# The four taps of one convolution move from TensorE to VectorE

**Trace summary.** The page is one execution under the profiler, slowest core; times in us unless marked ns, Lnnn a source line. Parts: engine busy times, 40 slices in busy tenths (PEclk is TensorE's granted clock), DMA queues, the critical chain, the costliest instruction groups (busy, mean ns, idle before and its releaser), DMA issues. The chain is left out here.

```text
span 435.3 us, 9255 instructions
## 1 busy us (share of the span) xinstructions
PE 399.8 (92%) x2646; PEld 324.7 (75%) x2646; DVE 337.1 (77%) x1183; ACT 267.7 (62%) x555; POOL 229.8 (53%) x268
## 2 busy tenths in 40 slices
PE   0899999999987778999999999999599999999995
PEld 0676778787765667888898888888477778778773
DVE  5899898888976664868677696957669988898863
ACT  3564666556665374777685958687346665665562
POOL 2465656666671345637282736445136665656552
PEclk9999999999998997999999999999989999999999
DMA  7500000000000000000000000000000000000001
GB/s 198 161 4 2 0 2 0 0 0 0 0 1 2 1 0 2 2 2 1 2 0 0 0 0 0 0 0 2 2 0 0 28 24 0 24 24 24 0 26 48
DMA packets 14569, 6.31 MB, mean 14 GB/s; under 512 B 4984, under 2 KB 14416, under 8 KB 14544
## 3 DMA queue, kind: packets, MB, share of 16 engines
q1 hardware_dynamic: 13440, 5.60, 4.7%
q10 hardware_dynamic: 1104, 0.41, 0.3%
HBM read 3.92 MB, written 2.10 MB: 14 GB/s over the span
## 5 line engine op out<-in xcount | busy, mean ns | idle before, releaser
L371 POOL TENSOR_TENSOR ffn_hl<-ffn_h,ffn_hh 128x512 fp32r<-128x512 f32 x78 | 100.8, 1293 | 76.7 <-ACT ffn_hh L420 76.5
L414 ACT ACTIVATE ffn_sil<-bank 128x512 f32<-128x512 f32 x80 | 47.8, 598 | 82.5 <-PE bank L77 82.5
L420 ACT ACTIVATE ffn_hh<-ffn_h 128x512 fp32r<-128x512 f32 x80 | 50.2, 627 | 7.1 <-DVE ffn_h L485 4.6
L477 DVE TENSOR_TENSOR ffn_pr<-ffn_sil,bank 128x512 f32<-128x512 f32 x64 | 43.3, 676 | 6.0 <-ACT ffn_sil L414 5.9
L485 DVE TENSOR_TENSOR ffn_h<-ffn_pr,bank 128x512 f32<-128x512 f32 x64 | 43.6, 681 | 3.2 <-PE bank L644 0.4
L1329 ACT ACTIVATE m_XB<-m_xdt 32x128 f32<-32x128 f32 x128 | 39.3, 307 | 1.6
L1190 POOL TENSOR_TENSOR m_rstd<-m_ve,const 128x4 f32<-128x4 f32 x8 | 8.3, 1036 | 58.1 <-DVE m_ve L1491 58.1
L75 PE MATMUL bank<-ffn_hh,wd_hi 128*128 128x512 f32 x80 | 36.4, 455 | 2.3 <-POOL ffn_hl L371 2.3
L75 PE MATMUL bank<-ffn_xh,wg_hi 128*128 128x512 f32 x80 | 33.3, 417 | 4.1 <-DVEq L494 3.3
L77 PE MATMUL bank<-ffn_xh,wg_lo 128*128 128x512 f32 x80 | 32.3, 404 | 0.0
L76 PE MATMUL bank<-ffn_xl,wg_hi 128*128 128x512 f32 x80 | 32.3, 404 | 0.0
(11 more groups left out here) (240 smaller groups left out, 1141.5 us busy)
## 6 DMA issues: line engine op xcount, KB each, us to landing
X<-L_attn_u SPq DMA_DIRECT2D x8, 256.0 KB, 4.4
out<-X SPq DMA_DIRECT2D x8, 256.0 KB, 2.3
const<-constants SPq DMA_DIRECT2D x1, 414.0 KB
wg_in<-L_ffn_routed_w SPq DMA_DIRECT2D x1, 256.0 KB, 5.8
wd_in<-L_ffn_routed_w ACTq DMA_DIRECT2D x1, 256.0 KB, 6.7
wu_in<-L_ffn_routed_w SPq DMA_DIRECT2D x1, 256.0 KB, 6.7
wo_rows<-L_attn_W_out SPq DMA_DIRECT2D x1, 128.0 KB
rbc<-L_attn_W_in SPq DMA_DIRECT2D x5, 8.0 KB
```

The lines of the kernel that those rows point to most:

```text
L371: pool.tensor_tensor(hl[c][:, :], h[c][:, :], hh[c][:, :], ALU.subtract).then_inc(hl_ready, 1)
L414: act.activation(sil[b][:, :], PG[b][:, :], ACT.Silu).then_inc(sil_ready, 1)
L420: act.activation(hh[c][:, :], h[c][:, :], ACT.Copy).then_inc(hh_ready, 1)
L477: dve.tensor_tensor(out[:, :], sil[b][:, :], PU[b][:, :], ALU.mult).then_inc(prod_ready, 1)
```

**Timings so far.**

| what | value |
|---|---|
| time, median of 3 runs | 438.28 us |
| time of the profiled execution; its span | 437.1 us; 435.3 us |
| steady Mamba steps | about 170 to 290 us of the span |
| busy in the span: TensorE, VectorE, ScalarE, GpSimd | 92%, 77%, 62%, 53% |
| one 128x512 matmul of x's convolution, page's mean | 0.40 us, overlapping the next |
| ScalarE, 128x512 from a bank (m_Eg), median | 598 ns |
| m_xdec, shortest and median of 8 | 689 and 1478 ns |
| granted TensorE clock, 170 to 290 us | 1.00 of full speed |

**Reference program.**

```python
zxbcdt = jnp.einsum('bld,ed->ble', u, W_in)
z, xBC, dt = ...                      # 128, 128 + 16 + 16 and 8 columns
dt = jax.nn.softplus(dt + dt_bias)
xBC = silu(conv(xBC, conv_w, taps=4, causal, one filter per channel) + conv_b)
x, Bm, Cm = ...                       # 128, 16 and 16 columns
y = _ssd(xh * dt[..., None], A * dt, Bm, Cm, CHUNK) + xh * Dskip[None, None, :, None]
y = jnp.concatenate([y, z], axis=-1)
y = (y - mu) / jnp.sqrt(var + 1e-05) * ln_w + ln_b
return jnp.einsum('ble,de->bld', y, W_out)
```

**Change tried.** x is projected with three matmuls instead of twelve, a step ahead (`project`). ScalarE copies the bank to xp (`x_copy`), VectorE makes the four taps from shifted views of xp (`tap`: one product, then three multiply-adds into xv), and ScalarE takes Silu of xv into one of two buffers xc (`x_out`, now for sequence s + 1). ScalarE's copies of x (`spread_x`) stand in two halves around `bc_out`. VectorE's `xdt_product` and TensorE's `xc_turn` come earlier in the step. Ahead of the loop the weights of x are no longer multiplied by taps: one transpose and 128 columns of high and low part in place of four and 512 (not shown).

```diff
-        xc, Cc, Bc = sb("xc", [P, L]), sb("Cc", [NC, L]), sb("Bc", [STATE, L])
+        xp, xv = sb("xp", [P, PAD + L]), sb("xv", [P, L])
+        xc = [sb(f"xc{p}", [P, L]) for p in range(2)]
+        Cc, Bc = sb("Cc", [NC, L]), sb("Bc", [STATE, L])
...
-            def x_out(s):
-                now(act, x_ready, s)
-                before(act, y_ready, s)
-                act.activation(xc[:, :], PX[:, :], ACT.Silu, bias=R["cb_x"][:, 0:1]).then_inc(xc_ready, 1)
+            def x_copy(s):
+                now(act, xp_ready, s)
+                before(act, conv_ready, s)
+                act.activation(xp[:, PAD:], PX[:, :], ACT.Copy).then_inc(xp_copied, 1)
+            def x_out(s, p):
+                now(act, conv_ready, s)
+                act.wait_ge(y_ready, s)
+                act.activation(xc[p][:, :], xv[:, :], ACT.Silu, bias=R["cb_x"][:, 0:1]).then_inc(xc_ready, 1)
...
             weights.scalar_rate(act)
+            x_copy(0)
             dt_exp(0)
-            x_out(0)
+            x_out(0, 0)
...
-            def spread_x(s):
-                now(act, xdt_ready, s)
-                before(act, y_ready, s)
-                for c in range(BLOCKS):
+            def spread_x(s, chunks):
+                if chunks[0] == 0:
+                    now(act, xdt_ready, s)
+                    before(act, y_ready, s)
+                for c in chunks:
                     for b in range(BLOCKS):
                         dst, src = spread_block(c, b)
                         i = act.activation(dst, src, ACT.Copy)
-                i.then_inc(xb_ready, 1)
+                if chunks[-1] == BLOCKS - 1:
+                    i.then_inc(xb_ready, 1)
...
+                    x_copy(1)
                     dt_exp(1)
                     act.wait_ge(xb_cleared, 1)
-                    spread_x(0)
+                    spread_x(0, range(BLOCKS))
                     exps(0)
+                    x_out(1, 1)
                     norm.scaled(act, 2, 0)
...
                 exps(s)
                 if not last:
+                    x_copy(s + 1)
                     dt_exp(s + 1)
-                x_out(s)
                 y_copy(s - 1)
+                spread_x(s, range(2))
                 bc_out(s)
-                spread_x(s)
+                spread_x(s, range(2, BLOCKS))
                 if not last:
+                    x_out(s + 1, 1 - p)
                     norm.scaled(act, s + 2, p)
...
+            def tap(s, k):
+                if k == 0:
+                    now(dve, xp_copied, s)
+                    before(dve, xc_ready, s)
+                    i = dve.tensor_scalar(xv[:, :], xp[:, 0:L], R["cw_x"][:, 0:1], None, ALU.mult)
+                else:
+                    dve.wait_ge(own_tap, s * PAD + k)
+                    i = dve.scalar_tensor_tensor(xv[:, :], xp[:, k:k + L], R["cw_x"][:, k:k + 1], xv[:, :], ALU.mult, ALU.add)
+                i.then_inc(conv_ready if k == PAD else own_tap, 1)
...
-            for line in (g.plus_two, g.inverse, g.ratio, g.square):
-                link(line())
+            dve.wait_ge(pads_cleared, 1)
+            for line, k in zip((g.plus_two, g.inverse, g.ratio, g.square), range(TAPS)):
+                g.own.mark(line())
+                tap(0, k)
+                g.own.ready()
...
                 def time_lines():
+                    tap(s + 1, 0)
                     apart(g.plus_two(), norm.moments, [0])
...
                     apart(g.term(1), norm.variance)
-                    apart(g.term(0), None)
+                    apart(g.term(0), tap, s + 1, 1)
                     apart(g.softplus(), None)
                     g.decay()
                     g.own.close()
+                    tap(s + 1, 2)
...
                     time_lines()
+                    tap(1, 3)
                     finish()
...
+                    xdt_product(s, p)
                     time_lines()
                 else:
+                    xdt_product(s, p)
...
                     residual(s - 1)
-                xdt_product(s, p)
                 if ahead:
                     block_decays(s + 1)
+                    tap(s + 1, 3)
                 xdec_product(s, p)
...
-            def conv(out, w, p, done, taps=range(TAPS)):
+            def project(s, p):
+                before(pe, xc_ready, s)
+                split_mm(pe, PX[:, :], R["wx_hi"][:, :], R["wx_lo"][:, :], xh[p][:, PAD:], xl[p][:, PAD:], True, True)\
+                    .then_inc(xp_ready, 1)
+            def conv(p, taps=range(TAPS)):
                 for k in taps:
-                    i = split_mm(pe, out, R[f"{w}_hi"][:, tile(k)], R[f"{w}_lo"][:, tile(k)], xh[p][:, k:k + L],
+                    i = split_mm(pe, PBC[:, :], R["wbc_hi"][:, tile(k)], R["wbc_lo"][:, tile(k)], xh[p][:, k:k + L],
                                  xl[p][:, k:k + L], k == 0, k == TAPS - 1)
                 if k == TAPS - 1:
-                    i.then_inc(done, 1)
+                    i.then_inc(bc_ready, 1)
...
-            conv(PX[:, :], "wx", 0, x_ready)
+            project(0, 0)
             sums(0)
...
+                if not last:
+                    now(pe, xp_copied, s + 1)
                 now(pe, cb_ready, s)
...
-                    groups(0)
                     times(1, 1)
+                    project(1, 1)
+                    groups(0, False)
...
-                conv(PX[:, :], "wx", p, x_ready)
+                if not last:
+                    project(s + 1, 1 - p)
                 now(pe, e1_ready, s)
                 y_turn(s - 1)
+                now(pe, e0_ready, s)
+                xc_turn(s, p)
                 before(pe, yo_ready, s)
-                conv(PBC[:, :], "wbc", p, bc_ready, range(TAPS - 1))
+                conv(p, range(TAPS - 1))
                 output(s - 1)
-                conv(PBC[:, :], "wbc", p, bc_ready, [TAPS - 1])
-                now(pe, e0_ready, s)
-                xc_turn(s)
+                conv(p, [TAPS - 1])
                 if not last:
                     sums(s + 1)
                 z_and_output(s, p, [0, 1])
-                groups(s)
+                groups(s, last)
```

More of the change, by code:

```diff
@@ L878, in __init__ @@
         W = TAPS * P
-        for name, n in (("wz", P + D), ("wx", W), ("wbc", W)):
+        for name, n in (("wz", P + D), ("wx", P), ("wbc", W)):
             sb(f"{name}_hi", [P, n], F32R)
@@ L892, in __init__ @@
         self.rz, self.rx, self.rbc, self.rdt = tmp("rz", [P, D]), tmp("rx", [P, D]), tmp("rbc", [P, D]), tmp("rdt", [HEADS, D])
-        self.cw_x, self.cw_bc = tmp("cw_x", [P, TAPS]), tmp("cw_bc", [P, TAPS])
-        self.tx, self.tbc = tmp("tx", [P, TAPS, D]), tmp("tbc", [P, TAPS, D])
+        sb("cw_x", [P, TAPS])
+        self.cw_bc = tmp("cw_bc", [P, TAPS])
+        self.tbc = tmp("tbc", [P, TAPS, D])
         self.wo_rows, self.wo_raw, self.wo, self.wo_z = (
@@ L900, in __init__ @@
             tmp("alog", [P, HEADS]), tmp("dskip", [P, HEADS]), tmp("dcol", [P, 1]), tmp("dcol8", [P, HEADS]))
-        (self.cleared, self.rows_in, self.small, self.own_skip, self.dt_turned, self.dt_high, self.dt_split, self.x_turned,
-         self.bc_turned, self.wo_turned, self.x_high, self.bc_high, self.z_high, self.raw_ready, self.wo_ready,
-         self.mean_ready, self.wo_z_ready, self.z_turned, self.rate_exp, self.weights_ready, self.rate_ready,
+        (self.cleared, self.rows_in, self.small, self.own_skip, self.turned, self.high_parts, self.dt_split, self.raw_ready,
+         self.wo_ready, self.mean_ready, self.wo_z_ready, self.z_turned, self.rate_exp, self.weights_ready, self.rate_ready,
          self.conv_split, self.taps_ready, self.centred) = sems(
-            "cleared rows_in small own_skip dt_turned dt_high dt_split x_turned bc_turned wo_turned x_high bc_high z_high "
+            "cleared rows_in small own_skip turned high_parts dt_split "
             "raw_ready wo_ready mean_ready wo_z_ready z_turned rate_exp weights_ready rate_ready conv_split taps_ready centred")
@@ L929, in sync @@
                  (self.rx[:, :], W_in[HALF:2 * HALF, :]), (self.rdt[:, :], W_in[DT0:DT0 + HEADS, :]),
-                 (self.cw_x[:, :], conv_w[0:HALF, 0, :]), (R["cb_x"][:, :], col(conv_b[0:HALF]))]
+                 (R["cw_x"][:, :], conv_w[0:HALF, 0, :]), (R["cb_x"][:, :], col(conv_b[0:HALF]))]
         for r in range(BLOCKS + 1):
@@ L953, in taps @@
         for t in range(TAPS):
-            engine.tensor_scalar(self.tx[:, t, :], self.rx[:, :], self.cw_x[:, t:t + 1], None, ALU.mult)
             i = engine.tensor_scalar(self.tbc[:, t, :], self.rbc[:, :], self.cw_bc[:, t:t + 1], None, ALU.mult)
@@ L975, in scalar_dt @@
     def scalar_dt(self, act):
-        act.wait_ge(self.dt_turned, 1)
-        act.activation(self.R["wdt_parts"][:, 0:HEADS], self.dt_bank[:, 0:HEADS], ACT.Copy).then_inc(self.dt_high, 1)
+        act.wait_ge(self.turned, 1)
+        act.activation(self.R["wdt_parts"][:, 0:HEADS], self.dt_bank[:, 0:HEADS], ACT.Copy).then_inc(self.high_parts, 1)
     def scalar_conv(self, act):
```

(70 more changed lines are left out.)

**After the run.** The edit cost 9.1% of the run time.

The changed kernel takes 480.95 us (median of 4 runs, 477.28 to 482.39) against 441.51 us (4 runs) of the kernel before beside it. The ratio is 1.091, 95% interval 1.085 to 1.097; it leaves out runs of the chip's slower state, so it is not quite the quotient of the two medians. The forecast was 441 us, range 432 to 448.

A forecast was written before the change was run, and what follows sets the result against it. With TensorE relieved, VectorE's loop was taken to set the step: 20.5 us against 19.95, +3 us over six steps; +1 before the loop, +2 first step, -3 last step, in all about +3, so 441 us, range 432 to 448.

The forecast's parts named there:

- TensorE's 2.2 us a step: Steady step: three of twelve matmuls of x's convolution (2.90 us) are left, so TensorE gives back about 2.2 us.
- its strongest counter-case: Taps at 0.55 us, m_xdec at 0.69: step about 19.0 us, kernel about 432; faster by over 2% had chance 0.08.
- the sum for a steady step: VectorE's step: 15.0 busy + 2.5 taps + 2.4 gap + some 0.6 short waits = 20.5 us against 19.95.
- 2.5 us for the taps: Four 128x512 taps on VectorE per step: the first at about 0.4 us, three at 0.7.
- 2.4 of the 3.0 us of VectorE's gap before m_xl: VectorE's 3.01 us gap before m_xl: TensorE's and ScalarE's work there keeps about 2.4 us of it.
- m_xdec, left in the sum at 1.48: VectorE's operation after m_aB: 1.48 us against 0.69 of m_xl; the last tap, coming there, may stretch too.
- VectorE's short waits: Steady step on VectorE: some 0.6 us of short waits added to the sum.
- The stretch ahead of the loop: Before the loop, the first sequence's x_out waits for a copy and four taps, less nine matmuls: +1 us.
- the first step: First step of the loop gets taps and one more Silu with its table: +2 us.
- the last stretch: Sixth steady step +0.5 us; last step, without taps or convolution of x, -3 us.

**Why the prediction was wrong.**

**The main cause.** The kernel is slower because TensorE's granted clock falls in every step. Before, TensorE was full and its clock 1.00 in the steady steps; after, it is 0.78 on average from 180 to 300 us, going between 1.00 and 0.50 (2.4 and 1.2 GHz). Ten idle matmuls in each of six steps, put where TensorE waits, brought the clock back to 1.00 there and took the kernel from 481 to 453.4 us. Beside the kernel before, measured with each, 9.1% more became 3.5% more: about three fifths of the loss. The same ten cut to 16 columns left it at 481.6 us.

**How it comes about.** Nine matmuls of 0.24 us left TensorE's list and four operations of 0.48 and 0.75 us came into VectorE's. Two of them, and the product m_xdt that was moved up, stand ahead of m_at_own, the end of the time steps, which TensorE's sums wait for: it starts 9.0 us after m_xl instead of 7.5, and TensorE gets there sooner. So TensorE stands idle for 1.53 us, does eight small matmuls, and stands for 0.61 us more. Which part of this hole is m_xdt's was not tested. Right behind it the clock goes to 0.50, for about 6 us in the shortest of five steady steps and for 12 us in another, and eight matmuls that took 1.13 us take 2.05. Those and the next ones feed VectorE's last products, so VectorE waits 1.47, 0.88 and 1.47 us in the shortest step, where it waits 0.54, 0.21 and 0.52 with the idle matmuls at the full clock; and its last product releases the next step. The saving on TensorE thus became a loss on the path. The Trainium skill, in "TensorE: Matmul & The Clock Gate", section "A second HAM failure mode: psum-queue depth-cycling", describes, for a bf16 kernel that cycles through its banks, short idle times between groups of matmuls that make the clock go back and forth between its two levels; the 2 us windows of this trace, at 1.00 and 0.50, agree.

**The step that failed.** The forecast took TensorE's 2.2 us a step for slack that costs nothing: it priced all matmuls at the durations of a kernel whose TensorE had no gap, while its own sum left TensorE idle for about 2.7 us of a step (20.5 us, less 17.8 for its list). In place of that slack the runs showed a clock of 0.78 and a steady step of 25.2 us. The trace before had the warning, in two windows behind waits of TensorE in the Mamba block (1.05 us up to 134.25 and 1.09 us up to 160.18; length, busy time and matmuls, clock):

```profile
134.00:138.00 4.00, 3.75 (x20) 0.57 0.00 0
162.00:168.00 6.00, 3.79 (x73) 0.50 0.01 3
```

For the same reason the forecast looked for its strongest counter-case on the fast side.

**What was right.** At the full clock the sum for a steady step held, in part by luck. It gave 20.5 us a step; with the idle matmuls a step took 20.7. It gave 2.5 us for the taps; they measured 0.48 + 0.75 + 0.75 + 0.74 = 2.72. It said that 2.4 of the 3.0 us of VectorE's gap before m_xl would stay; 2.41 to 2.69 stayed in five steps. Two terms missed by about as much, one each way: m_xdec, left in the sum at 1.48, fell to 0.70 us, as the last tap now stands before it, and that tap did not stretch (0.74); and VectorE's short waits, put at some 0.6 us, were 1.46 us in the step with the idle matmuls that was read.

**What else was mis-sized.** The stretch ahead of the loop was put at +1 us and measured +4.4; the first step at +2 and measured +7.9; the last stretch, a steady step and the last step, at +0.5 and -3 and measured +8.1. In the last stretch most is the clock again: with the ten idle matmuls, at 1.00, it was +1.2. Ahead of the loop it is about half the clock and half the taps: m_at_own starts 10.1 us after m_xl instead of 7.8, with and without fourteen idle matmuls there, and these took the excess to +2.3. With idle matmuls in the first step and an earlier copy of x as well, the first two came down to +1.9 and +2.9, but then the step behind them rose by 4.3 us, at a clock of 0.50 to 0.77 for 9 us in it. So the 453 us of the kernel with idle matmuls are not yet the kernel at full clock throughout; that one was not reached, and how the remaining 12 us above the forecast divide between the clock and the new order of the first and the last step stays open.

**Even at best there was little to win.** The kernel before, with nine of its twelve matmuls of x left out and nothing added, took 436.7 us, 0.6% less (ratio 0.989 to 0.998). Its steps at a clock of 1.00 took 19.3 to 19.4 us instead of 19.9: of 2.2 us freed on TensorE 0.5 to 0.6 came back, since the loop through VectorE and ScalarE was nearly as long. In two of five steps the clock fell to 0.92 and 0.91 on average, and this was lost again. So freeing TensorE bought almost nothing even before the taps were paid. The split of ScalarE's copies into two halves did nothing measurable (452.9 against 452.8 us).

**What to carry to other kernels.**

Here the clock was 1.00 in the steady steps of the kernel before and of the one with ten idle matmuls a step, where TensorE waited at most 0.36 us at a time; in the kernels in which longer waits opened it fell in most steps, though not in all. Before moving matmuls to another engine, find which waits will open in TensorE's list, look in the clock rows for what happened where it waits already, and price the stretch behind each new hole at the lower clock too. If work must go, test with idle matmuls in the holes whether the time is the clock's or the chain's; put where TensorE is not waiting, they only lengthen the chain. And a 92% busy engine says little about what freeing it is worth when the loop through the others is as long.

**What was not expected of the hardware.**

The clock fell behind holes as short as 1.53 and 0.61 us with eight small matmuls between them, and stayed at 0.50 for 6 to 12 us while TensorE was full again. With three of the four taps left out, one list of work ran a step in 19.1 us at a clock of 1.00 and in 24.0 us at 0.79.

A hole did not always cost the clock. In that kernel a wait of 1.04 us at the same place left the clock at 1.00 in one step and was followed by 0.50 in the next. And in two runs with the same idle matmuls in the loop, TensorE waited 1.7 and 2.0 us in the last step: in one the clock stayed at 1.00 and the last stretch took 38.5 us, in the other, with fourteen idle matmuls more ahead of the loop, it fell to 0.92 on average and the stretch took 41.5 us.

Beside GpSimd's products and sum on 128x512, VectorE's operations of 32 elements took 0.60 us instead of 0.17 and 1.33 instead of 0.19. The Trainium skill, in "SBUF — State Buffer", section "SBUF: two separate sides", says that a GpSimd operation that reads SBUF and a VectorE operation with two SBUF inputs exclude each other for the whole instruction; the end of the long one, at 212.30 us beside GpSimd's at 212.24, agrees; the shorter one ended in the middle of GpSimd's second product, and doesn't show it.
